# A selective scan that reads its decay from the PSUM bank in which it was made

## The diff under test

The exponential writes its result over its own input, in the PSUM bank of the spread dt, and the scan reads it there. The SBUF ring of decays and the exponential's wait for a free slot of it are gone. Since the bank now stays in use until the scan has ended, the spread of dt waits for the scan of the tile before, and both it and the exponential are issued one tile ahead instead of two. The spread of u stays two tiles ahead.

```diff
-        da = sb("da", [128, DRING, L])
...
-                inc(dve.tensor_tensor_scan(hs[:, g % RING, :], da[:, g % DRING, :], dbu[:, g % 2, :], 0.0,
+                inc(dve.tensor_tensor_scan(hs[:, g % RING, :], da_ps[:, :], dbu[:, g % 2, :], 0.0,
                                            ALU.mult, ALU.add), "scan_done")
...
             def decay(b, g):
                 act.wait_ge(S["dt_bc"], stepno(b, g))
-                if not (isfirst(b) and g < DRING):
-                    act.wait_ge(S["scan_done"], stepno(b, g) - DRING)
-                go("da_rdy", da[:, g % DRING, :], da_ps[:, :], ACT.Exp, scale=a_neg[:, g:g + 1])
+                go("da_rdy", da_ps[:, :], da_ps[:, :], ACT.Exp, scale=a_neg[:, g:g + 1])
...
-                    if g < NG - 2 or after:
-                        decay(*ahead(b, g, 2))
+                    if g < NG - 1 or after:
+                        decay(*ahead(b, g, 1))
...
             decay(0, 0)
             g_parts_out(0)
-            decay(0, 1)
...
                 if not (isfirst(b) and g < 1):
-                    pe.wait_ge(S["da_rdy"], stepno(b, g) - 1)
+                    pe.wait_ge(S["scan_done"], stepno(b, g) - 1)
                 spread(b, g, da_ps[:, :], dt_parts, dt3).then_inc(S["dt_bc"], 1)
...
                     if g < NG - 2 or after:
                         spread_u(*ahead(b, g, 2))
-                    if g < NG - 2 or after:
-                        spread_dt(*ahead(b, g, 2))
+                    if g < NG - 1 or after:
+                        spread_dt(*ahead(b, g, 1))
...
             spread_u(0, 1)
-            spread_dt(0, 1)
```

## The program it belongs to

```python
A = -jnp.exp(A_log)                      # (128 channels, 16 states)
def step(hstate, t_in):
    dt_t, B_t, C_t, sg_t, x_t = t_in
    dA = jnp.exp(dt_t[..., None] * A)
    hstate = dA * hstate + dt_t[..., None] * B_t[:, None, :] * x_t[..., None]
    y_t = jnp.sum(hstate * C_t[:, None, :], axis=-1)
    s_t = jnp.mean(hstate * jax.nn.sigmoid(sg_t)[:, None, :], axis=1)
    return (hstate, (y_t, s_t))
```

## Baseline

| what | before |
|---|---|
| time, median of 3 runs | 272.72 us (272.44 to 274.03) |
| the profiled execution's span | 271.7 us |
| VectorE (DVE) busy | 239.8 us, 88% of the span |
| TensorE (PE) busy | 227.7 us, 84% |
| GpSimd (POOL) busy | 138.5 us, 51% |
| ScalarE (ACT) busy | 130.1 us, 48% |
| chain that ended last: TensorE, VectorE, issue | 30%, 28%, 16% |

### One profiled run, no edit

How to read it: one execution, slowest core, us unless ns; L and a number is a source line. 1 busy time by engine, 2 the same in 40 slices (tenths; PEclk the granted TensorE clock), 3 DMA queues, 4 the chain that set the end, 5 groups by cost and what they waited for, 6 DMA issues and landing times.

```text
span 271.7 us, 3457 instructions
## 1 busy us (share of the span) xinstructions
PE 227.7 (84%) x819; PEld 77.4 (28%) x821; DVE 239.8 (88%) x431; ACT 130.1 (48%) x239; POOL 138.5 (51%) x105
## 2 busy tenths in 40 slices
PE   7899969994799999669859999687969986999581
PEld 2532224420222234213212344122222232222130
DVE  3798735999999999999995999999988899999765
ACT  3885443873433778753322788554223354322040
POOL 1020312499633546876375456875484465356532
PEclk9997557997579999979997999797997999999898
DMA  6926420001741000002641000004621000000101
GB/s 184 377 52 77 138 78 1 0 19 35 93 136 29 0 1 5 19 16 47 94 133 39 0 0 0 19 19 64 119 87 42 0 0 0 0 2 0 40 0 39
DMA packets 11438, 13.62 MB, mean 50 GB/s; under 512 B 752, under 2 KB 9632, under 8 KB 11168
## 3 DMA queue, kind: packets, MB, share of 16 engines
q1 hardware_dynamic: 11424, 13.47, 20.3%
HBM read 7.17 MB, written 4.19 MB: 42 GB/s over the span
## 4 chain that ended last, share of the span: by engine, by line
PE 30%; DVE 28%; issue 16%; DMA 13%; SPq 9%; ACT 3%; DVEq 1%; ACTq 0%
PE f_ps L1111 9%; DMA u_moved<-u 8%; DVE hs L397 7%; SPq L232 7%; DVE dbu L389 4%; DMA u_parts<-u_moved 4%; PE y_ps L1146 3%; PE u_ps L1073 3%; PE g_ps L1105 3%; PE da_ps L1073 2%; PE s_ps L1132 2%; DVE cv L375 2%; DVE xg L410 2%; DVE dt L380 2%; SPq L243 2%
## 5 line engine op out<-in xcount | busy, mean ns | idle before, releaser
L920 POOL TENSOR_TENSOR hc<-hs,c_row 128x512 f32<-128x512 f32 x63 | 83.9, 1332 | 95.9 <-DVE hs L397 57.5
L397 DVE TENSOR_TENSOR_SCAN hs<-da,dbu 128x512 f32<-128x512 f32 x64 | 91.4, 1427 | 0.3 <-PE y_ps L1146 0.3
L642 ACT ACTIVATE da<-da_ps,a_neg 128x512 f32<-128x512 f32 x64 | 43.7, 683 | 80.4 <-PE da_ps L1073 75.5
L1111 PE MATMUL f_ps<-xg,wr 128*128 128x512 f32 x128 | 74.9, 670 | 0.0
L410 DVE TENSOR_TENSOR xg<-g_ps,xn_ch 128x512 f32<-128x512 f32 x64 | 42.9, 671 | 11.0 <-PE g_ps L1105 11.0
L389 DVE TENSOR_TENSOR dbu<-u_ps,b_row 128x512 f32<-128x512 f32 x64 | 43.4, 679 | 6.2 <-PE u_ps L1073 4.7
L1105 PE MATMUL g_ps<-g_parts,sel_ex 48*128 48x512 bf16 (+1 forms) x64 | 26.0, 407 | 22.4 <-DVE xg L410 22.2
L1073 PE MATMUL u_ps<-u_parts,sel_ch 96*128 (+1 forms) x60 | 25.0, 417 | 7.4 <-DMA u_parts<-u_moved 7.3
L1111 PEld LDWEIGHTS f_ps<-xg,wr 128*128 128x128 f32 x128 | 26.2, 212 | 15.2 <-issue 6.6
L1105 PEld LDWEIGHTS g_ps<-g_parts,sel_ex 48*128 48x128 bf16 x64 | 6.0, 93 | 68.2 <-issue 67.8
L1073 PE MATMUL da_ps<-dt_parts,sel_ch 96*128 (+1 forms) x60 | 24.8, 413 | 0.0
(11 more groups left out here) (178 smaller groups left out, 296.8 us busy)
## 6 DMA issues: line engine op xcount, KB each, us to landing
dt_moved<-dt SPq DMA_DIRECT2D x12, 128.0 KB
u_moved<-u SPq DMA_DIRECT2D x12, 128.0 KB
dt_parts<-dt_moved SPq DMA_DIRECT2D x4, 384.0 KB, 6.6
u_parts<-u_moved SPq DMA_DIRECT2D x4, 384.0 KB, 3.3
x_tok<-in_x SPq DMA_DIRECT2D x4, 256.0 KB, 4.5
wr<-in_w_r SPq DMA_DIRECT2D x1, 1024.0 KB, 7.6
x_ch<-in_xT SPq DMA_DIRECT2D x1, 1024.0 KB, 8.6
b_row<-bc_rows SPq DMA_DIRECT2D x4, 256.0 KB, 5.2
```

The costliest lines, as they stand in the source:

```text
L397: inc(dve.tensor_tensor_scan(hs[:, g % RING, :], da[:, g % DRING, :], dbu[:, g % 2, :], 0.0, ALU.mult, ALU.add), "scan_done")
L642: act.activation(dst, src, func, **kw).then_inc(S[name], 1)
L920: pool.tensor_tensor(dst, a, b, op).then_inc(S[name], 1)
L1111: mm = pe.matmul(f_ps[:, :], wr[:, e, :], xg[:, e % 2, :], start=False, stop=(e == E - 1))
```

## A guess before measuring

The prediction took VectorE to bound the kernel where the change acts. A loss of 17 us against a gain of some 11 us made it 6 us slower: 278 us, range 267 to 288 us.

## Timing with the edit

Change in run time: +1.1%.

| what | before | after |
|---|---|---|
| time, median of 20 runs each | 274.0 us (270.8 to 278.12) | 276.13 us (273.46 to 279.37) |
| ratio to before, 95% interval | 1 | 1.0111 (1.0079 to 1.0142) |
| span of the profiled execution | 271.7 us | 277.6 us |
| VectorE busy in it | 239.8 us | 222.3 us |
| VectorE idle in it (span less busy) | 31.9 us | 55.3 us |

By the ratio the kernel became 1.1% slower, about 3 us; the medians differ by 2.1 us.

A forecast was written before the change was run, and what follows sets the result against it.

The forecast's parts named there:

- VectorE bounds the kernel: Where the change acts, VectorE sets the time: scans alone are 91.4 us of the span, with almost no idle time before.
- scans with both inputs in SBUF are stretched beside GpSimd: Scans on VectorE: 1242 ns median but 1427 ns mean, the excess read as interference from GpSimd multiplications reading SBUF.
- 64 times 185 ns: Scans on VectorE: with one input out of SBUF the excess may go, gaining 11.8 us.
- the loop of scan, spread and exponential: Plain step, scan to scan: dt's spread must await the scan, so 2.6 us instead of 2.31 us, 0.3 us more.
- Two handoffs: Two more handoffs between engines in the new loop, estimated at 0.15 us each.
- everything behind the blocked spread waits too: TensorE, in order: its step with one additional matmul group took 2.71 us; about 36 of 64 steps lose 0.35 us, 12.6 us.
- the second step of a batch: Each batch's second step, three additional groups on TensorE: perhaps 1 us more each, 4 us in all.
- the exponential has no lead left: ScalarE: the exponential also queues behind other work there with no lead; no size was given.
- A loss of 17 us: Whole kernel: the forecast's total cost, including 12.6 us for about 36 steps and 4 us for second steps.
- a gain of 11 us: Scans on VectorE: the forecast's gain from the vanished excess, put at 11.8 us and then at some 11 us.
- the strongest way to the other side: Whole excess goes, VectorE's additional work hides most of the loop, 5 us loss remains: 266 us; faster by over 1%: 0.22.

## Looking back

### Why the prediction was right

The outcome is the difference of two large terms, and the runs separate them. With the decay left in SBUF, one tile ahead, but with the spread of dt waiting for the scan, the kernel took 288.82 us, 1.0576 of the kernel before; with that one wait put back to the exponential it took 275.81 us, 1.0042 of it. Main cause of the slowdown: the single PSUM bank makes the spread of dt wait for the scan, and TensorE, which runs in order, does everything behind it late. That costs 14.6 us (5.3%), measured with the decay in SBUF. Reading the decay from PSUM gives back 12.7 us (1.0576 to 1.0111). Each of these two has an uncertainty of about 3 us. The lost lead of one tile adds 0.4%, within its uncertainty. The three are steps from one kernel to the next, so they add up to the measured 1.1%, 3 us, by the way they are taken, and their sum is no further evidence.

- That VectorE bounds the kernel, and that scans with both inputs in SBUF are stretched beside GpSimd, was right (26 of 64 took over 1.3 us before, each beside a GpSimd instruction; none after). That it is GpSimd's reads that do it was argued, and no run separates them from its writes. The gain was put at 64 times 185 ns, 11.8 us. The scans became 13.6 us shorter (91.4 to 77.8 us), since the mean fell to 1216 ns. The sum had taken the old median of 1242 ns as undisturbed, but over half of the old scans overlapped with GpSimd, and those that did not took 1214 ns in the mean. 12.7 of the 13.6 us reached the end.
- That the loop of scan, spread and exponential makes a plain step 0.3 us longer was too much. Two handoffs had been estimated at 0.15 us each; the trace shows 0.06 us from scan to spread and 0.04 us from exponential to scan. A plain step went from 2.31 to 2.40 us, so the 0.35 us that the sum put on each of about 36 steps is not what was lost there.
- That everything behind the blocked spread waits too was right, and is the main cause. It was spread evenly in the sum, 0.35 us in about 36 steps, 12.6 us. In the trace it sits in few steps: in the last batch two of fifteen lost 2.3 us each (2.32 to 4.64 us and 2.31 to 4.60 us), the others less than 0.5 us. The largest part that an experiment singled out is one that the prediction did not see: the scan of a tile waits for the state sums before it reuses a slot of the state ring. These sums now stand behind the spread, so the ninth scan of the last batch waited 2.24 us, and scans waited 9.7 us for sums in all, against 0.3 us. With the scan waiting for the state means instead, the kernel took 268.67 us, 0.9866 of the kernel before, which is 6.7 us less than the changed one.
- That the second step of a batch, with its three additional groups on TensorE, costs 1 us more held in part: in the two middle batches the step went from 3.85 and 4.18 us to 4.86 us, with a wait of 1.2 us for the gate spread against 0.2 and 0.5 us before; in the last batch it stayed (4.42 and 4.43 us, with a wait of 0.75 us in both kernels). The first batch, where this step also waits for transfers, tells little.
- That the exponential has no lead left and queues behind ScalarE's other work was true and cost little: scans waited 3.6 us for exponentials, in 6 places, and with the lead alone lost the kernel took the time of the one before.
- A loss of 17 us against a gain of 11 us gave 6 us. The terms as they stand, 16.6 and 11.8 us, give 4.8 us, which is still the predicted 278 us on the 272.72 us before. The loss was 14.6 us and the gain 12.7 us, 2.0 us less and 0.9 us more, so the difference came out smaller than forecast: 276.13 us was measured where 278 us was predicted.
- That the loss came out so near is in part luck. Its place, TensorE behind the waiting spread, was foreseen; its sum was not made of the right parts: plain steps were put too high, and the waits for state sums, the four longest with TensorE at 1.2 GHz in them or just before them, were left out.

Named as the strongest way to the other side was a loss of only 5 us, the rest hidden behind VectorE's work. It did not come so, but it was one bank away: with two banks for the decay, and one for u, the kernel took 259.12 us.

### What to carry to other kernels

Moving one of two SBUF inputs of a VectorE instruction into PSUM is worth at most what GpSimd takes from it: read it from the spread between the shortest and the mean duration of the same instruction (here 64 times the 219 ns from 1208 to 1427, 14.0 us, of which the scans gained 13.6). But a result that stays in a PSUM bank lengthens the bank's use up to its last reader, and on an engine that runs in order the instruction that refills the bank takes all behind it along; look for what stands behind that wait, and who waits for it, rather than at the new loop alone. Where a buffer is freed, let the writer wait for the last reader of that buffer itself, and not for a later event that implies it.

### What the runs showed of the hardware

The handoffs are shorter than the 0.15 us that had been estimated: 0.06 us from the end of a scan on VectorE to the start of a matmul that waits for it, 0.04 us from ScalarE to VectorE.

A scan that reads PSUM costs no more than one that reads SBUF: 1198 ns at the shortest against 1208. The exponential became shorter when its output moved to PSUM, 683 ns in the mean before, 660 ns after. Pages of the kernel before and of the changed one:

```profile
L642 ACT ACTIVATE da<-da_ps,a_neg 128x512 f32<-128x512 f32 x64 | 43.7, 683 | 80.4 <-PE da_ps L1073 75.5
L641 ACT ACTIVATE da_ps<-da_ps,a_neg 128x512 f32<-128x512 f32 x64 | 42.3, 660 | 102.0 <-PE da_ps L1069 93.0
```

The Trainium skill, "PSUM — Partial Sum Buffer", section "Specifications (TRN2)", says of ScalarE's writes "faster to PSUM than to SBUF"; these rows agree.

TensorE's granted clock lengthened the long waits. Windows of the changed kernel before the ninth scan of the last batch (stretch and its length in us; busy us and instructions of TensorE, its weight loads, VectorE, ScalarE and GpSimd; granted clock; DMA share and GB/s):

```profile
235.00:237.00 2.00, 1.07 (x3) 0.40 (x3) 2.00 (x3) 0.65 (x2) 1.00 (x1) 0.99 0.00 0
237.00:239.00 2.00, 2.00 (x9) 0.20 (x8) 0.05 (x1) 0.74 (x2) 0.27 (x1) 0.50 0.00 0
```

From 2.4 GHz it went to 1.2 GHz, 0.50, after TensorE had been idle for 1.51 us before the spread; the state sums then took 1.94 us, against 1.06 us for the same group at 209.18 us. That lengthened the wait of 2.24 us by up to 0.9 us. The idle time alone does not explain the fall: in the kernel whose scan waits for the state means, TensorE was idle for 1.52 us at the same place, the granted clock stayed at 1.00, and the sums took 1.07 us.

The other batches show the same price. The four long waits of scans for state sums in the changed kernel (2.22, 1.94, 2.27 and 2.24 us) all stand in or just behind stretches at 1.2 GHz. In the kernel with the same order of waits but the decay in SBUF, two of these four waits fell into stretches at 2.4 GHz and took 1.19 us each, and the two with sums at 1.2 GHz took 2.22 and 2.62 us. By these rows I estimate that the clock makes about 4 of the 9.7 us for which scans waited for sums (the four long waits are 8.67 us, four times 1.19 us are 4.76). It is not what makes the changed kernel slower as a whole: the mean granted clock of the two profiled executions is 0.895 before and 0.890 after, and the clock fell in stretches of the kernel before as well.
